# Attention over a sparse graph: the unit loop in periods of four, wider visits of the weighting, late projections as whole blocks, the last group by query tile

## What was changed

The step of one unit becomes a period of four units, with a list of its own on each of the three engines. A visit of the weighting takes four key tiles (one visit in a period, from period 3 on). The three late query blocks are projected whole, one in each of the periods 0 to 2, all in the bank `ps_o`, and their low part is made by VectorE from the bank rather than by ScalarE and GpSimd. The units of the last group go by query tile (four heads of tile 0, then four of tile 1); its weighting, move, transpose, division, addition and store are done tile by tile, in `ps_s`. The three transpose banks go round from the start.

```diff
-INVERT_AT, WEIGH_AT, MOVE_AT, TURN_AT, DIVIDE_AT = 3, 2, 10, 12, 13
+LAST_UNITS = UNITS - GROUP_UNITS
+ROUND = 4
+ROUNDS = UNITS // ROUND
+WEIGH_FROM = 3
-WEIGH_TOGETHER = 2
 def unit(u):
     pair, r = divmod(u, PAIR_UNITS)
+    h, s = divmod(r, PAIR)
+    if u >= LAST_UNITS:
+        s, j = divmod(u - LAST_UNITS, GH)
+        h = H - GH + j
+    return PAIR * pair + s, h, s
+def visit(q):
+    w = q - WEIGH_FROM
+    return divmod(w, 2) if 0 <= w < 2 * (GROUPS - 1) else None
...
 # GpSimd: the low parts of the late blocks go
-                for m in range(EARLY_BLOCKS, BLOCKS):
-                    ...
-                    nc.gpsimd.tensor_tensor(low.bitcast(f32r), low, stage(s, c, 0), ALU.subtract).then_inc(late_lo, 1)
...
 # ScalarE
+            for q in range(ROUNDS):
+                u = ROUND * q
+                exponentials(u)
+                n = finished(q)
+                if n is not None:
+                    move_o(n)
+                if q == 0:
+                    copy_v(NT - LATE_V)
+                exponentials(u + 1)
+                if q == 0:
+                    copy_v(NT - 1)
+                if q < WEIGH_FROM:
+                    stage_high(EARLY_BLOCKS + q)
+                move(u - 2)
+                move(u - 1)
+                move(u)
+                exponentials(u + 2)
+                move(u + 1)
+                exponentials(u + 3)
...
 # VectorE
+            for q in range(ROUNDS):
+                u = ROUND * q
+                masked_max(u)
+                masked_max(u + 1)
+                move(u - 2)
+                move(u - 1)
+                masked_max(u + 2)
+                move(u)
+                if q < WEIGH_FROM:
+                    stage_low(EARLY_BLOCKS + q)
+                masked_max(u + 3)
+                move(u + 1)
+                n = finished(q)
+                if n is not None:
+                    invert_sums(n)
+                    divide(n)
...
 # TensorE
+            def weigh_last_values(s):
+                pe.wait_ge(max_done, UNITS - 1)
+                for k in range(NT):
+                    if k % TPH == 0:
+                        pe.wait_ge(pt_moved[k // TPH], LAST_UNITS + GH * (s + 1))
+                    for j in range(GH):
+                        h = H - GH + j
+                        last = nc.tensor.matmul(ps_s[HD * j:HD * (j + 1), s, 0:P], v[:, k, HD * h:HD * (h + 1)],
+                                                pT[turned_to(LAST_UNITS + j)[0]][:, k, s], start=(k == 0), stop=(k == NT - 1))
+                last.then_inc(last_pv_done, 1)
-            for step in range(STEPS):
-                if step + S_SLOTS < UNITS:
-                    scores(step + S_SLOTS)
-                ...
-                    turn_probs(u, 0)
-                ...
-                        weigh_values(n, together)
-                ...
-                    turn_output(n)
-                ...
-                    turn_probs(u, 1)
-                ...
-                    project_kq(*term)
+            for q in range(ROUNDS):
+                u = ROUND * q
+                if q > 0:
+                    scores(u)
+                turn(u - 3, 0)
+                turn(u - 3, 1)
+                n = finished(q - 1)
+                if n is not None:
+                    turn_output(n)
+                if q > 0:
+                    scores(u + 1)
+                else:
+                    scores(2)
+                    project_v(NT - 1)
+                    scores(3)
+                if q < WEIGH_FROM:
+                    for n in range(len(TERMS)):
+                        project_kq(EARLY_BLOCKS + q, n)
+                else:
+                    weigh_values(*visit(q))
+                turn(u - 2, 0)
+                turn(u - 1, 0)
+                turn(u - 2, 1)
+                if q > 0:
+                    scores(u + 2)
+                turn(u - 1, 1)
+                turn(u, 0)
+                if q > 0:
+                    scores(u + 3)
+                turn(u, 1)
+            turn(UNITS - 3, 0)
+            turn(UNITS - 3, 1)
+            weigh_values(GROUPS - 2, 1)
+            turn(UNITS - 2, 0)
+            turn(UNITS - 2, 1)
+            turn(UNITS - 1, 0)
+            turn(UNITS - 1, 1)
+            weigh_last_values(0)
+            turn_output(GROUPS - 2)
+            weigh_last_values(1)
+            turn_last_output(0)
+            turn_last_output(1)
```

More of the change, by code:

```diff
@@ L47 @@
 K_BLOCKS = KC * NHALF
-INVERT_AT, WEIGH_AT, MOVE_AT, TURN_AT, DIVIDE_AT = 3, 2, 10, 12, 13
-STEPS = UNITS + DIVIDE_AT
+LAST_UNITS = UNITS - GROUP_UNITS
+ROUND = 4
+ROUNDS = UNITS // ROUND
+WEIGH_FROM = 3
 T_BANKS = 3
-RING_FROM = 10
 K0, K1, Q0, Q1 = range(4)
@@ L61 @@
 ADD_FROM = (0, 1, 2, 4, 5, GROUPS - 1)
-WEIGH_TOGETHER = 2
 LATE_V = 2
 EARLY_BLOCKS = BLOCKS - KC
-LATE_BLOCKS_FROM = 1
 STD_TILES = ((0, 2), (2, TPH), (TPH, NT))
@@ L71 @@
 STACKED = DMA * len(TERMS)
-DVE_HALVES = 0
 DVE_MASKS = 2
@@ L84, in unit, with turned_to, finished, turn @@
     pair, r = divmod(u, PAIR_UNITS)
[L85 to L91, removed]
+    h, s = divmod(r, PAIR)
[3 more added lines that the diff above has]
+    return PAIR * pair + s, h, s
+def turned_to(u):
+    t, h, s = unit(u)
+    return (t // PAIR * H + h) % T_SLOTS, s
+def visit(q):
+    w = q - WEIGH_FROM
+    return divmod(w, 2) if 0 <= w < 2 * (GROUPS - 1) else None
+def finished(q):
+    n, half = divmod(q - WEIGH_FROM, 2)
+    return n if half == 1 and 0 <= n < GROUPS - 1 else None
 def turned_order():
     order = []
-    for step in range(STEPS):
-        u, n = step - 1, due(step, TURN_AT)
+    def turn(u, half):
         if 0 <= u < UNITS:
-            order.append((u, 0))
+            order.append((u, half))
+    for q in range(ROUNDS):
[3 more added lines that the diff above has]
+        n = finished(q - 1)
         if n is not None:
             order.append((n, "o"))
-        if 0 <= u < UNITS:
-            order.append((u, 1))
-    first = 2 * RING_FROM
+        turn(u - 2, 0)
[4 more added lines that the diff above has]
+        turn(u, 1)
+    for u in range(UNITS - 3, UNITS):
+        turn(u, 0)
+        turn(u, 1)
+    order.append((GROUPS - 2, "o"))
     banks, last, here = {}, {}, {}
     for i, turned in enumerate(order):
-        b = i % 2 if i < first else (i - first) % T_BANKS
+        b = i % T_BANKS
         banks[turned], last[turned] = b, here.get(b)
@@ L194, in gnn_layer_kernel @@
         ps_h = (*ps_t, ps_o)
-        ps_v = (ps_t[2], ps_o)
+        ps_v = (ps_o, ps_t[2])
         def kq_bank(m):
-            return ps_s[:, m % 4] if m < EARLY_BLOCKS else ps_v[m % 2][:, 0]
+            return ps_s[:, m % 4] if m < EARLY_BLOCKS else ps_o[:, 0]
         x_ld = [sem(f"x_ld{i}") for i in range(len(X_TILES))]
@@ L225, in gnn_layer_kernel @@
         v_copied, v_biased = sem("v_copied"), sem("v_biased")
-        kq_full, late_lo = sem("kq_full"), sem("late_lo")
         adj_early_ld, adj_ld = sem("adj_early_ld"), sem("adj_ld")
@@ L241, in gnn_layer_kernel @@
         res_done = sem("res_done")
-        last_res_done = sem("last_res_done")
+        last_pv_done, last_o_moved = sem("last_pv_done"), sem("last_o_moved")
+        last_ot_done, last_ri_done = sem("last_ot_done"), sem("last_ri_done")
+        last_o_done, last_res_done = sem("last_o_done"), sem("last_res_done")
         xr_ld = sem("xr_ld")
         out_st = sem("out_st")
[L246 to L262, removed]
         block = ctx.enter_context(nc.Block())
@@ L327, in _ @@
                         if j == 0:
-                            sp.wait_ge(late_lo, KC)
+                            sp.wait_ge(kq_lo, BLOCKS)
                         stack_q1(j)
@@ L333, in _ @@
                     sp.dma_start(rows(out, pair)[:, :, 0:D - P], x_res[:, :, 0:D - P]).then_inc(out_st, DMA)
-                    sp.wait_ge(last_res_done, 1)
-                    sp.dma_start(rows(out, pair)[:, :, D - P:D], x_res[:, :, D - P:D]).then_inc(out_st, DMA)
+                    for s in range(PAIR):
+                        sp.wait_ge(last_res_done, s + 1)
+                        sp.dma_start(rows(out, pair)[:, s, D - P:D], x_res[:, s, D - P:D]).then_inc(out_st, DMA)
                 else:
@@ L338, in _ @@
                     sp.dma_start(rows(out, pair), x_res[:]).then_inc(out_st, DMA)
-            sp.wait_ge(out_st, DMA * (PAIRS + 1))
+            sp.wait_ge(out_st, DMA * (PAIRS + PAIR))
         @block.gpsimd
@@ L392, in finish_late @@
                     nc.gpsimd.tensor_tensor(v[:, t, :], v[:, t, :], b_v[:], ALU.add).then_inc(v_biased, 1)
-                for m in range(EARLY_BLOCKS, BLOCKS):
-                    s, c = BLOCK_ORDER[m]
-                    pool.wait_ge(kq_full, m - EARLY_BLOCKS + 1)
-                    low = stage(s, c, 1)
-                    nc.gpsimd.tensor_tensor(low.bitcast(f32r), low, stage(s, c, 0), ALU.subtract).then_inc(late_lo, 1)
             pool.wait_ge(m_done, DVE_MASKS)
@@ L467, in _ @@
                 stage_high(m)
```

(139 more changed lines are left out.)

## The program it belongs to

```python
h = maximum(layernorm(x), 0)
q, k, v = (split_heads(h @ W + b) for W, b in ((Wq, bq), (Wk, bk), (Wv, bv)))
scores = einsum("bhqd,bhkd->bhqk", q, k) / sqrt(32) + beta * adj
scores = where(adj > 0, scores, -9e15)
out = einsum("bhqk,bhkd->bhqd", softmax(scores), v)
return x + merge_heads(out)          # all in fp32
```

## Baseline

| what | us |
|---|---|
| time, median of 3 runs | 247.92 (247.85 to 248.0) |
| profiled execution, its own time | 247.63 |
| its span, slowest core | 245.8 |
| busy: TensorE matmul | 236.3 (96%) |
| busy: VectorE | 208.0 (85%) |
| busy: ScalarE | 185.3 (75%) |
| busy: GpSimd | 89.7 (37%) |

### One profiled run, no edit

The page is one execution under the profiler, slowest core; times in us unless marked ns, Lnnn a source line. Parts: engine busy times, 40 slices in busy tenths (PEclk is TensorE's granted clock), DMA queues, the critical chain, the costliest instruction groups (busy, mean ns, idle before and its releaser), DMA issues.

```text
span 245.8 us, 5351 instructions; the slowest of 8 cores (244.7 to 245.8 us)
## 1 busy us (share of the span) xinstructions
PE 236.3 (96%) x1991; PEld 179.9 (73%) x1991; DVE 208.0 (85%) x373; ACT 185.3 (75%) x331; POOL 89.7 (37%) x77
## 2 busy tenths in 40 slices
PE   7599999999999999999999999999999999999993
PEld 7477889987867676776767677677777767777751
DVE  2989773688879999999999999999999999999931
ACT  2436330489979888988889888898988989898840
POOL 2255999312279018868100395931010010100100
PEclk9979999999999999999999999999999999999998
DMA  5987799984200200110456702003000000030001
GB/s 143 280 296 155 201 231 213 233 205 109 79 0 0 89 0 3 19 70 0 152 128 148 170 12 85 3 0 112 19 1 4 0 3 0 33 98 3 0 4 64
DMA packets 11462, 20.67 MB, mean 84 GB/s; under 512 B 1958, under 2 KB 7340, under 8 KB 11436
## 3 DMA queue, kind: packets, MB, share of 16 engines
q1 hardware_dynamic: 9804, 15.61, 24.5%
q0 software_dynamic: 1632, 4.72, 6.9%
HBM read 9.31 MB, written 1.57 MB: 44 GB/s over the span
## 4 chain that ended last, share of the span: by engine, by line
PE 86%; DVE 6%; ACT 2%; issue 2%; DMA 1%; POOL 0%; SPq 0%; DVEq 0%; ACTq 0%
PE ps_t L789 35%; PE ps_o L808 19%; PE ps_s L767 18%; PE ps_s L730 6%; PE ps_o L747 3%; PE ps_t L747 3%; DVE xb L543 2%; DMA xb<-in_x 1%; PE ps_t L817 1%; DVE hT L549 1%; PE ps_o L730 1%; ACT prob L486 1%; DVE prob L633 1%; DVE stats L529 1%; ACT pT L497 1%
## 5 line engine op out<-in xcount | busy, mean ns | idle before, releaser
L486 ACT ACTIVATE prob<-prob,nmax 128x1024 f32<-128x1024 f32 x96 | 110.7, 1153 | 30.0 <-DVE nmax L633 29.1
L633 DVE CUSTOM_DVE_ANT_0 prob<-ps_s,mask 128x1024 f32<-128x1024 f32 x96 | 116.0, 1210 | 0.0
L789 PEld LDWEIGHTS ps_t<-ident,prob 128*128 128x128 f32 x768 | 89.0, 140 | 32.7 <-issue 19.3
L789 PE MATMUL ps_t<-ident,prob 128*128 128x128 f32 x768 | 111.0, 275 | 0.8 <-ACT pT L497 0.8
L646 DVE COPY pT<-ps_t 128x512 f32<-128x512 f32 x96 | 66.2, 689 | 15.4 <-PE ps_t L789 14.8
L767 PE MATMUL ps_s<-ks,qs 96*128 96x512 f32 x192 | 67.4, 432 | 0.0
L497 ACT COPY pT<-ps_t 128x512 f32<-128x512 f32 x96 | 54.6, 570 | 0.8 <-PE ps_t L789 0.8
L808 PE MATMUL ps_o<-pT,v 128*32 128x256 f32 x768 | 51.0, 385 | 0.6 <-issue 0.6
L385 POOL TENSOR_TENSOR x_res<-o_sb,x_res 128x256 f32<-128x256 f32 x11 | 8.0, 729 | 100.6 <-DVE o_sb L661 100.6
L808 PEld LDWEIGHTS ps_o<-pT,v 128*32 128x32 f32 x768 | 20.4, 109 | 16.8 <-issue 8.3
L767 PEld LDWEIGHTS ps_s<-ks,qs 96*128 96x128 f32 x192 | 29.9, 191 | 0.9
(11 more groups left out here) (64 smaller groups left out, 151.2 us busy)
## 6 DMA issues: line engine op xcount, KB each, us to landing
ks<-k_stage SPq DMA_DIRECT2D x36, 128.0 KB, 3.5
adj_t<-in_adj POOLq DMA_DIRECT2D x6, 512.0 KB, 3.7
qs<-xb SPq DMA_DIRECT2D x12, 192.0 KB, 3.1
qs<-xb POOLq DMA_DIRECT2D x24, 64.0 KB, 3.1
x_res<-in_x SPq DMA_DIRECT2D x4, 384.0 KB, 3.5
out<-x_res SPq DMA_DIRECT2D x3, 384.0 KB, 2.8
mask<-in_adj SPq DMA_DIRECT2D x2, 512.0 KB, 9.7
xb<-in_x SPq DMA_DIRECT2D x4, 192.0 KB, 3.8
```

What stands on the lines that cost most here:

```text
L486: nc.scalar.activation(p[:], p[:], ACT.Exp, bias=nmax[pair % 2][:, s, h:h + 1], scale=-1.0, accum_out=rsum[pair % 2][:, s, h:h + 1]).then_ ...
L633: nc.vector.tensor_tensor_reduce(out=prob[u % P_SLOTS][:], in0=ps_s[:, b:b + 2, :], in1=mask[t % (2 * PAIR)][:].rearrange("p (a n) -> p a ...
L789: last = nc.tensor.transpose(ps_t[T_BANK[u, half]][:, 0, P * k:P * (k + 1)], prob[u % P_SLOTS][:, cols], ident[:])
```

## Expected

The prediction took TensorE to set the loop's pace, VectorE close behind. From 247.9 us it took 5.5 for switching, added 1.0 for new waits and took 1.3 at the end: 242.1 us, range 239.0 to 247.5.

## Timing with the edit

New time over old: 0.983, so faster.

The changed kernel takes 243.76 us (median of 4 runs, 243.42 to 244.13) against 247.96 us: ratio 0.983, 95% interval 0.981 to 0.985, so 4.2 us faster. The span of the slowest core falls from 245.8 to 242.2 us.

A forecast was written before the change was run, and what follows sets the result against it.

The forecast's parts named there:

- the two sources: Gains forecast in the unit loop, 5.5 us from less TensorE switching, and at the kernel's end, 1.3 us.
- The saving per period: Unit loop: one four-tile visit replacing two of two spares TensorE 0.13 + 0.13 us in four units, 5.5 us over 21 periods.
- One microsecond for new waits: Unit loop: two maxima side by side, two score slots and three transpose banks leave little slack; 1 us taken off the gain.
- The sum: Whole kernel: 247.9 - 5.5 + 1.0 - 1.3 = 242.1 us; in the loop, 7.41 us TensorE against 7.24 VectorE for four units.
- The moves of the late blocks to VectorE fall in a stretch where nothing is tight: Stretch where late query blocks are handled: shifting this work to VectorE was taken as harmless, with no term in the sum.
- The end: Last group: half its weighting can run before the last units arrive; 1.3 us saved, half-width matmuls paying more for weights.
- The way to the other side: Unit loop: a 1.87 us visit starves the other engines, 0.093 us lost per unit, 8.9 us in all, 250 us; slower 0.20.

## Afterwards

### Why the prediction was right, and by how much it missed

The forecast was 242.1 us (239.0 to 247.5); measured were 243.76. The direction and the two sources were right, and the gain was 4.2 us in place of 5.8. The saving in the loop was right by its mechanism; the end came out near its number by luck; a stretch that was taken to cost nothing made the larger part of the miss.

**The main cause.** The kernel is faster because TensorE, which sets the pace, changes less often between weighting and other work. One visit of four key tiles with what it costs the work beside it takes 2.00 us and two visits of two take 2.30, so TensorE needs 7.51 us for four units, not 7.79. Measured were 7.789 before and 7.603 after, which is 3.3 us over units 16 to 88. This is not the visit's doing alone. With four-tile visits in the old list of steps the kernel took 261.3 us, 8.43 us for four units, because VectorE stood idle for 1.20 us at each visit. With the new lists but two maxima on VectorE taken apart it took 268.5 us. With the new lists and each visit split in two it took 254.3 us; that run had new waits of its own, so it does not give the size of the switching, which comes from the costs just named. The wide visit makes the gain, and the new list of VectorE, which has two maxima to work on while the visit runs, is what lets it be had.

**The saving per period** (four units) was put at 0.13 + 0.13 us; the trace has 0.30. The step holds.

**One microsecond for new waits** was too little. TensorE needs 7.51 us for four units and gets 7.603, so the waits are 0.09 us a period, 1.7 us over units 16 to 88. The wait is for a row maximum, and VectorE is behind it: when its moves were made a quarter shorter, four units took 7.537 us and the kernel 242.05. The sum set 7.41 us of TensorE against 7.24 of VectorE, so 0.17 us of room in four units. Both were a little low: 7.41 leaves out the transposes of the output (0.22 us in eight units), and at the measured 7.789 us for four units VectorE's 37.60 of 40 us are 7.32. The room of nearly 0.2 us stands, but it is an average. In every second period VectorE also has a reciprocal and a division and does not wait at all; in the others it waits 0.39 us for the transposes behind the visit.

**"The moves of the late blocks to VectorE fall in a stretch where nothing is tight"** failed. This is the larger part of the miss. With the low parts given back to GpSimd the kernel took 242.05 us, and units 0 to 16 took 32.5 us in place of 33.9. In the changed kernel four units of that stretch take 8.30 us, with TensorE waiting 0.6 us for a row maximum in each. VectorE did have idle time there in the kernel before, where it was busy seven to eight tenths of the stretch from 49 to 74 us (its line on the page before, busy tenths in 40 slices of the span; the ninth to twelfth digits):

```profile
DVE  2989773688879999999999999999999999999931
```

But the 0.7 us of a low part stands between two maxima in VectorE's fixed list, with only two score slots ahead, and so delays the next scores. Three such parts, 2.2 us of work, cost 1.4 us.

**The end** was put at 1.3 us; from the last maximum to the end it is 1.4 us less. With the last group as before, behind the new loop, the kernel took 244.7 us and the end 13.3 us in place of 12.35, so the order by query tile gives 1.0 us. The number came out near, but not for the reasons given. Half of the weighting was to run ahead of the last units; in the changed kernel it still begins behind all their transposes, at 234.54 us, and only ahead of the last move. That moved its start by 0.3 us; the other 0.7 us lie behind the weighting, where the first tile's move runs beside the second tile's weighting and the last steps work on half the columns. And matmuls of half the width did not pay more: sixty-four instructions of 128 columns end after 1.95 us, thirty-two of 256 columns after 1.93.

**The way to the other side**, a visit of 1.86 us that leaves the others dry, is real and larger than thought: it was priced at 250 us, and when only one side of the change was in place the kernel took 261.3 and 268.5 us. The change avoids it by the order on VectorE; the prediction named the two maxima side by side only as a lack of slack.

### What to carry to other kernels

Price a change between kinds of matmul from the distances of their starts, and when you widen a run to spare it, count what the next engine has in its list for exactly that long; a longer run without a fuller list behind it gave 14 us of loss in place of 4 us of gain. Idle time in a busy share is not room: an instruction put between two members of a closed ring (here scores, maximum, exponential, transposes, moves) can cost most of its length, even where its engine was busy only seven to eight tenths; here 2.2 us of such work cost 1.4. Once two engines are within 3% of each other, an average of their work says little, and the period with the extra work decides.

### What the runs showed of the hardware

Narrow fp32 matmuls in 128 x 32 tiles cost the same for the same columns: 64 instructions of 128 columns took 1.95 us and 32 of 256 took 1.93, with their weight loads beside them. Going from 128 x 128 work to such a run and back costs about 0.3 us at both lengths seen here: about 0.15 at the transposes beside it, for a run of 16 instructions (0.59 for 0.44) as for one of 32 (1.46 for 1.32), and 0.14 in the run itself, since two runs of 16 took 2.00 us and one of 32 took 1.86.
